# Sparse graph attention: one compact edge list per tile in place of slots per row

**Profiler page.** How to read it: one execution, slowest core, us unless ns; L and a number is a source line. 1 busy time by engine, 2 the same in 40 slices (tenths; PEclk the granted TensorE clock), 3 DMA queues, 4 the chain that set the end, 5 groups by cost and what they waited for, 6 DMA issues and landing times.

```text
span 206.2 us, 2484 instructions; the slowest of 8 cores (202.9 to 206.2 us)
## 1 busy us (share of the span) xinstructions
PE 149.2 (72%) x701; PEld 90.4 (44%) x701; DVE 134.9 (65%) x598; ACT 26.2 (13%) x81; POOL 89.6 (43%) x107
## 2 busy tenths in 40 slices
PE   0799994699335697999970399909996958999500
PEld 0478882277002133875840175303442424486400
DVE  0099999005017359929998797489489789895620
ACT  8000000002010011012003011201211021203200
POOL 8400000000774780786379047368137558513510
PEclk9999999589955588599997579995999999999955
DMA  6999999999999999999999269895530000000010
GB/s 111 266 321 343 332 339 348 335 350 334 351 302 343 315 339 342 333 321 355 312 304 328 80 186 262 297 390 205 133 112 13 26 18 15 26 0 25 22 48 3
DMA packets 10581, 45.81 MB, mean 222 GB/s; under 512 B 2926, under 2 KB 4735, under 8 KB 5568
## 3 DMA queue, kind: packets, MB, share of 16 engines
q1 hardware_dynamic: 7744, 43.52, 63.5%
q0 software_dynamic: 2816, 2.06, 4.3%
HBM read 50.07 MB, written 1.08 MB: 248 GB/s over the span
## 4 chain that ended last, share of the span: by engine, by line
DMA 30%; PE 18%; issue 17%; DVE 14%; POOL 13%; SPq 3%; ACT 1%; POOLq 1%; DVEq 0%
DMA ADJ<-adj 30%; POOL GATH L1081 10%; PE agg_ps L393 6%; PE pk L378 4%; SPq L314 2%; PE wide L361 2%; DVE places L595 2%; DVE Z L796 2%; DVE Y L707 1%; POOL rstd L1103 1%; PE maskT_ps L448 1%; DVE prod L569 1%; PE h_ps L411 1%; PE maskT_ps L452 1%; DVE group_sums L830 1%
## 5 line engine op out<-in xcount | busy, mean ns | idle before, releaser
L1081 POOL DMA_INDIRECT GATH<-x,ids x58 | 62.9, 1085 | 19.6 <-issue 19.6
L378 PE MATMUL pk<-ADJ,D 128*128 128x512 fp8e4 x128 | 40.9, 457 | 16.8 <-DMA ADJ<-adj 13.6
L1069 POOL TENSOR_TENSOR pool_gate<-pool_zero 128x1 f32<-128x1 f32 x9 | 1.7, 194 | 73.7 <-DVE pens L616 73.7
L471 PE MATMUL wide<-X,Z 128*32 128x256 f32 x128 | 31.6, 397 | 0.0
L361 PE MATMUL wide<-X,nth 128*128 128x256 f32 x128 | 29.9, 396 | 0.5 <-DMA X<-x 0.5
L378 PEld LDWEIGHTS pk<-ADJ,D 128*128 128x128 bf16 x128 | 11.8, 106 | 38.4 <-issue 16.5
L361 PEld LDWEIGHTS wide<-X,nth 128*128 128x128 f32 x128 | 25.7, 201 | 5.3 <-issue 1.4
L569 DVE CUSTOM_DVE_ANT_0 prod<-X,wa 128x256 f32<-128x256 f32 x72 | 25.1, 422 | 0.0
L569 DVE CUSTOM_DVE_ANT_0 prod<-GATH,wa 128x256 f32<-128x256 f32 x58 | 20.7, 419 | 3.4 <-DMA GATH<-x,ids 3.4
L471 PEld LDWEIGHTS wide<-X,Z 128*32 128x32 f32 x128 | 13.5, 113 | 15.8 <-issue 5.3
L393 PE MATMUL agg_ps<-diag,GATH 128*128 128x128 f32 x148 | 19.6, 289 | 0.0
(11 more groups left out here) (141 smaller groups left out, 165.5 us busy)
## 6 DMA issues: line engine op xcount, KB each, us to landing
ADJ<-adj SPq DMA_DIRECT2D x31, 1024.0 KB
X<-x SPq DMA_DIRECT2D x8, 1024.0 KB, 17.3
out<-Y SPq DMA_DIRECT2D x8, 128.0 KB
ADJ<-adj SPq DMA_DIRECT2D x2, 512.0 KB, 5.6
GATH<-x,ids POOLq DMA_INDIRECT x58, 2.1
Z<-W_T SPq DMA_DIRECT2D x1, 256.0 KB, 2.8
W_sb<-W SPq DMA_DIRECT2D x1, 256.0 KB, 4.8
a<-attn SPq DMA_DIRECT2D x1, 2.0 KB, 2.8
```

Source lines behind the costliest of these rows:

```text
L378: done = nc.tensor.matmul(pk[t % 2][:], D16[:, k, :], low_bytes[:, 4 * b * BW:4 * (b + 1) * BW:4], start=(k == 0), stop=(k == BLOCKS - 1))
L471: done = nc.tensor.matmul(wide[0:HR, 0:D], Z[:, j, :], X[:, j, :], start=(j == 0), stop=(j == NX - 1))
L1081: pool.indirect_dma_start(out=GATH[:, r, k * D:(k + 1) * D], out_offset=None, in_=x, in_offset=bass.IndirectOffsetOnAxis(ap=ids[:, r, k:k ...
```

**Timings so far.**

- median time (3 runs, 209.39 to 211.39): 209.84 us
- span of the profiled execution, slowest core (the page has no time of its own for it): 206.2 us
- spans of the eight cores: 202.9 to 206.2 us
- mean granted TensorE clock, die 0 / die 1: 0.861 / 0.860 of full speed
- busy: TensorE matmul / VectorE / GpSimd / ScalarE: 72 / 65 / 43 / 13%
- moved by DMA: 45.81 MB

**Computes.**

```python
def gnn(adjacency, features, W, attn):          # adjacency 8192x8192 int32, features 8192x256
    h = features @ W                            # W 256x256
    s1, s2 = h @ attn[:256, 0], h @ attn[256:, 0]
    e = leaky_relu(s1[:, None] + s2[None, :], negative_slope=0.2)
    e = where(adjacency > 0, e, -9e15)
    return elu(softmax(e, axis=1) @ h)
out = layernorm(x + gnn(adj, x, W, attn), axis=-1)
```

**Change tried.** The slots per row are gone. A tile's edges are numbered through: each row's offset is a matmul with a triangular matrix of ones, ScalarE makes for each row a 0/1 range over the list of 256 to 512 places, and matmuls with it put each row's places, score and number beside its edges. 26 gathers of 128 edges each then replace 58. The softmax's maxima and weights are made per edge, and the sum is a matmul of the gathered rows with a weight matrix [edge, row], together with the denominators. Heavy rows of tiles 0 and 1 become a list of their own (32 rows, four gathers), after their places are taken from strips of words; the dense path stays for rows that fit no list. Rows without an edge form a last list of two gathers, finished once the mean of x is known. The x chunks 1 to 7 are loaded after the adjacency, and the mean is made with x as the stationary operand and one column moving. Several tasks move to ScalarE and GpSimd. Every engine's tasks are put in order by tables of planned times in steps of an unnamed unit.

```diff
-KS = (8, 8, 8, 7, 7, 7, 7, 6)
...
+TILE_OF = (0, 1, 2, None, 3, 4, 5, 6, 7, None)
+ITEM_OF = (0, 1, 2, 4, 5, 6, 7, 8)
+SLOT = (0, 1, 2, 9, 3, 4, 5, 6, 7, 8)
+EB = (4, 3, 3, 4, 2, 2, 2, 2, 2, 2)
...
+    LATE = 2
+    LON_EB = EB[LONELY]
...
+            sp.dma_start(X[:, 0:U, :], x_chunks[0]).then_inc(x_loaded[0], 16)
             for q in range(Q):
                 if q >= ADJ_RING:
                     sp.wait_ge(packed, q - ADJ_RING + 1)
-                if q < Q - 1:
-                    sp.dma_start(ADJ[:, q % ADJ_RING, :], adj[q]).then_inc(adj_loaded[q % ADJ_RING], 16)
+                sp.dma_start(ADJ[:, q % ADJ_RING, :], adj[q]).then_inc(adj_loaded[q % ADJ_RING], 16)
+                if q == 3:
+                    sp.dma_start(W_sb[:], W.rearrange("(c p) d -> p c d", p=P)).then_inc(W_loaded, 16)
+            for c in range(1, CHUNKS):
+                if c < CHUNKS - 1:
+                    sp.dma_start(X[:, U * c:U * (c + 1), :], x_chunks[c]).then_inc(x_loaded[c], 16)
                 else:
-                    half = QW // 2
-                    sp.dma_start(ADJ[:, q % ADJ_RING, 0:half], adj[q, :, 0:half])\
-                        .then_inc(adj_loaded[q % ADJ_RING], 16)
-                    sp.dma_start(ADJ[:, q % ADJ_RING, half:], adj[q, :, half:]).then_inc(last_loaded, 16)
-                for t in range(T):
-                    if stored_after(t) == q:
-                        store(t)
-            for t in range(T):
-                if stored_after(t) >= Q:
-                    store(t)
-            for b in range(2):
-                sp.wait_ge(out_stored[b], 16 * (T // 2))
-            sp.wait_ge(rows_stored, 16)
+                    sp.dma_start(X[:, U * c:U * (c + 1) - LATE, :], x_chunks[c, :, 0:U - LATE, :])\
+                        .then_inc(x_loaded[c], 16)
+                    sp.dma_start(X[:, U * (c + 1) - LATE:, :], x_chunks[c, :, U - LATE:, :]).then_inc(x_end_loaded, 16)
...
+            def add_offsets(i):
...
+                nc.tensor.matmul(lists[:, 0:1], before[:], count[:, SLOT[i]:SLOT[i] + 1], start=True, stop=True)\
+                    .then_inc(offset_ready, 1)
...
+            def list_edges(i):
+                pe.wait_ge(ranges_ready, i + 1)
+                if i not in (HEAVY, LONELY):
+                    pe.wait_ge(ids_found, TILE_OF[i] + 1)
+                to = lists_of(i)
+                for k in range(EB[i]):
+                    done = nc.tensor.matmul(to[:, k, :], inside[:, i % RING, k * P:(k + 1) * P], info_of(i),
+                                            start=True, stop=True)
+                done.then_inc(listed_edges, 1)
...
+                for k in range(EB[i]):
+                    done = nc.tensor.matmul(edges[:, k * P:(k + 1) * P],
+                                            zr[:, i % RING, k:k + 1].broadcast_to([P, P]), ident[:],
+                                            start=True, stop=True)
...
+                    for k in range(EB[i]):
+                        nc.tensor.matmul(agg_ps[:, c * n:(c + 1) * n], gath(i, k)[:, c * P:(c + 1) * P],
+                                         weights_of(i, k), start=(k == 0), stop=(k == EB[i] - 1))
+                for k in range(EB[i]):
+                    done = nc.tensor.matmul(agg_ps[0:n, C * P:C * P + 1], weights_of(i, k), ones[:, 0:1],
+                                            start=(k == 0), stop=(k == EB[i] - 1))
...
-            def turn_agg(t):
...
+            def list_heavy():
+                pe.wait_ge(onehot_ready, 1)
+                pe.wait_ge(words_copied, 2)
+                for v in range(STRIPS):
+                    for t in range(2):
+                        nc.tensor.matmul(far_ps[v * HR:(v + 1) * HR, 0:SW], onehot[:, t, :],
+                                         words[:, t, v * SW:(v + 1) * SW], start=(t == 0), stop=(t == 1))
+                for t in range(2):
...
+            def add_to_mean(c, first, last):
+                for j in range(U * c + first, U * c + last):
+                    for o in range(C):
+                        done = nc.tensor.matmul(mean_ps[:, o:o + 1], X[:, j, o * P:(o + 1) * P], nth[:],
+                                                start=(j == 0 and o == 0), stop=(j == NX - 1),
+                                                skip_group_check=True)
...
+            def project_mean():
+                pe.wait_ge(mean_copied, 1)
+                pe.wait_ge(elu_ready, ITEMS - 1)
+                for c in range(C):
+                    done = nc.tensor.matmul(h_ps[:, 0:D], meanT[:, c:c + 1].broadcast_to([P, P]), W_sb[:, c, :],
+                                            start=(c == 0), stop=(c == C - 1))
+                done.then_inc(lone_h_ready, 1)
...
+                for c in at(MEAN_AT, s):
+                    add_chunk(c)
...
+            pe.wait_ge(x_end_loaded, 16)
+            add_to_mean(CHUNKS - 1, U - LATE, U)
+            project_mean()
...
-                if s == MID + LIST_AT:
-                    list_rows(0, MID_TILES)
...
-                    if s == MID + SUM_AT[part]:
-                        dense_sum(0, part)
...
+            def select(i):
+                r, eb, n = i % RING, EB[i], slots_of(i)
+                of = lists_of(i)
+                dve.wait_ge(listed_edges, i + 1)
+                if i >= RING:
+                    dve.wait_ge(weights_ready, i - RING + 1)
+                link(dve.tensor_copy(picked[:, r, 0:eb, :], of[:, :, n:n + 3]))
+                linked()
+                for k in range(eb):
+                    link(dve.scalar_tensor_tensor(out=slots[:, k, 0:n], in0=edge_place[:, k, 0:n],
+                                                  scalar=picked[:, r, k, 0:1], in1=of[:, k, 0:n], op0=ALU.is_equal,
+                                                  op1=ALU.mult, accum_out=idf[:, k:k + 1]))
+                linked()
+                dve.tensor_scalar(ids[:, r, 0:eb], idf[:, 0:eb], -1.0, TO_ID, ALU.mult, ALU.add)\
+                    .then_inc(selected, 1)
...
+            def score_edges(i):
+                r, eb = i % RING, EB[i]
+                dve.wait_ge(gathered[r], gathered_by(i))
+                linked()
+                for k in range(eb):
+                    dot(gath(i, k), 1, picked[:, r, k, 1:2], z[:, k:k + 1])
+                dve.wait_ge(dots, dots_made[0])
+                link(dve.scalar_tensor_tensor(out=leaky[:, 0:eb], in0=z[:, 0:eb], scalar=SLOPE, in1=z[:, 0:eb],
+                                              op0=ALU.mult, op1=ALU.max))
+                linked()
+                dve.scalar_tensor_tensor(out=zr[:, r, 0:eb], in0=picked[:, r, 0:eb, 2], scalar=1.0, in1=leaky[:, 0:eb],
+                                         op0=ALU.min, op1=ALU.mult).then_inc(scores_ready, 1)
...
+                dve.tensor_tensor_reduce(masked[:, 0:w], edges[:, 0:w], outside[:, i % 2, 0:w], 1.0, FLOOR,
+                                         ALU.subtract, ALU.max, peak[:, SLOT[i]:SLOT[i] + 1]).then_inc(maxed, 1)
...
+            def extract_heavy():
+                dve.wait_ge(strips_copied, 1)
+                for j in range(FAR_ROUNDS):
+                    eight = slice(8 * j, 8 * j + 8)
+                    dve.memset(gate[:, 4:5], 0.0)
+                    link(dve.max(far_vals[:, eight], far_words[:, j % 2, :]))
+                    linked()
+                    dve.memset(gate[:, 5:6], 0.0)
+                    link(dve.max_index(far_places[:, eight], far_vals[:, eight], far_words[:, j % 2, :]))
+                    if j + 1 < FAR_ROUNDS:
+                        dve.memset(gate[:, 6:7], 0.0)
+                        link(dve.match_replace(far_words[:, (j + 1) % 2, :], far_vals[:, eight], far_words[:, j % 2, :],
+                                               0.0))
...
+            def add_lonely():
...
+                for k in range(LON_EB):
+                    link(dve.tensor_tensor(lone_y[:, k, :], gath(LONELY, k), lone_h[:], ALU.add))
+                    linked()
+                    link(dve.bn_stats(lone_stats[:, k, :], lone_y[:, k, :]))
+                    linked()
+                    dve.memset(gate[:, 7:8], 0.0)
...
+            def mark_ranges(i):
...
+                act.activation(dist[:, i % 2, 0:w], edge[:, 0:w], ACT.Abs, bias=ncentre[:, n:n + 1])\
+                    .then_inc(distances, 1)
+                act.wait_ge(distances, i + 1)
+                act.activation(outside[:, i % 2, 0:w], dist[:, i % 2, 0:w], ACT.Relu, scale=BIG, bias=nreach[:, n:n + 1])\
+                    .then_inc(bars_ready, 1)
+                act.wait_ge(bars_ready, i + 1)
+                act.activation(inside[:, i % RING, 0:w], outside[:, i % 2, 0:w], ACT.Relu, scale=-1.0,
+                               bias=ones[:, 0:1]).then_inc(ranges_ready, 1)
...
+                for k in range(EB[i]):
+                    done = act.activation(p[:, i % 2, k:k + 1], peaks[:, k:k + 1], ACT.Exp, bias=zr[:, i % RING, k:k + 1],
+                                          scale=-1.0)
```

(243 more changed lines are left out.)

1243 lines of the change are left out of this document (709 added, 534 removed).

**Forecast.** It took the late adjacency stream and the work behind its last pack as the bound: 117 + 38 + 10 = 165 us of span, 169 with 3.6 us from span to median; range 158 to 184 us, 0.95 for faster.

**Effect.** Slower: a run takes 9.2% more time than it did.

The kernel after takes 228.34 us (median of 4 runs, 227.55 to 229.47), the kernel before 209.62 us in the same series: a ratio of 1.0916, 95% interval 1.0843 to 1.0988. It is 19 us slower. (A run in which one die is slower at a lower clock counts in the medians but not in the ratios, so a ratio need not be the quotient of two medians, and the kernel with only the packs put ahead, disturbed so in three of its four runs, is read by its one other run, 237.85 us.) The profiled execution took 228.6 us, its slowest core (core 2) 226.9 us.

A forecast was written before the change was run, and what follows sets the result against it.

The forecast's parts named there:

- 117 us to the last pack: Adjacency stream: 105 us of loading, 4 us of start and 7 us for stalls, last quarter packed at about 117 us.
- 38 for the last tile's chain: Behind the last pack: the last tile's chain, longer in steps but with two gathers instead of six, about 38 us.
- 10 for the rows without edges: End of the kernel: rows without edges end last, with projection, layernorm and two stores, about 10 us.
- 3.6 from span to time: Whole kernel: the median stood 3.6 us above the span before, taking 165 us of span to 169.
- some 30 us, beside the remaining x: Mean behind the last pack: 224 passes at 0.13 us, some 30 us, beside remaining x landing near 140 us.
- a clock at half through the tail: Milder rival, in the tail: half clock doubles the mean's 30 us, to about 190 us, still faster; no separate chance given.
- The 7 us for stalls: Adjacency stream: 7 us allowed for stalls, of the kind the slower stretch before shows.
- VectorE would be relieved: VectorE: loses 64 scores of keys, about 22 us of 25.1.
- 48 us were forecast from the last pack to the end of the span: Tail behind the last pack: 38 us for the last tile's chain plus 10 us for rows without edges.
- 34.9 MB: Adjacency stream: data to load before the last pack, 34.9 MB at 333 GB/s, taking 105 us.
- the fallback to the dense path: Rival: a core has rows fitting no list, the dense path runs uncovered, about 235 us; 0.04 for slower.
- the gathers shrank: GpSimd: loses 32 of 58 gathers, about 35 us of 62.9.

The follow-up runs named there:

- run 45: Not a run's number: "in the run 45 us of passes" means the run of the kernel after the whole change, 228.34 us, with 45 us of the mean's passes.

**Why the prediction was wrong.**

The forecast was 169 us with 0.95 for faster; measured were 228.34 us, slower than before by a factor of 1.0916. The sum was 117 us to the last pack, 38 for the last tile's chain, 10 for the rows without edges, and 3.6 from span to time. Of the 59 us by which it fell short, 21.7 went when the mean was made with x as the moving operand again, 20.6 more when nothing waited for the gathers' landing, and 17 remain.

**The main cause of the slower time is the mean with x stationary, at half TensorE's clock, behind the last pack.** In this form each 128x128 block of x is the stationary operand and the vector of 1/N the one moving column; x is taken in eight chunks, and chunks 1 to 7 stand behind the last pack. The forecast gave their 224 passes "some 30 us, beside the remaining x", and did not put them in the sum. Both parts of that step failed.

- Size: the passes cost 45 us on the chain. Chunk 0 of the mean, which ran earlier, took 4.13 us on the slowest core (granted clock 0.94 from 100 to 108 us) and 3.71 us on cores 4 to 6, where the clock stood at 1.00 throughout; those behind the last pack took 6.8 us each as long as the clock stood at 0.50. With x moving and the vector of 1/N stationary a chunk took 3.70 us at the full clock. So at the full clock the two forms cost the same, 26 us for seven chunks. The clock is the difference.
- Clock: twice on the slowest core a chunk in the one-column form began at a clock of 1.00, and both times the clock fell to 0.50 within it, with no gap in the records: at 107.0 us in chunk 0 (103.9 to 108.1 us) and at 189.0 us in the chunk from 186.4 us. With x moving it rose to 1.00 within the first chunk behind the last pack and stood there from 160 to 180 us. So the wait before the last pack began the half clock, and the form kept it.
- Place: from 143.8 to 212 us TensorE had no gap, and each piece of the mean stood in front of a tile's matmuls in its fixed order. These ran at half the clock too: eight aggregation matmuls took 2.05 us in place of 1.05.
- Shown by: with x moving again and nothing else changed the kernel took 206.66 us, 21.7 us less, and the ratio to before went from 1.0916 to 0.9872, with intervals that do not overlap. With the mean's sums over chunks 1 to 7 left out it took 207.54 us.

The forecast did name "a clock at half through the tail" as a milder rival, with 190 us, and still faster than before. That clock came, and the 21 us that the rival added to 169 are near the 21.7 us measured, but in part by luck: it had 60 us of passes take the place of the last tile's 38, and in the run 45 us of passes stood between the tiles' matmuls. The time came out 38 us above that rival, because the sum below it was short elsewhere.

**The second step that failed is the end of the adjacency: 117 us were forecast, and the last quarter was packed at 142.3 us.** The 7 us for stalls were the mis-sized term: the end came 25 us later than forecast. The DMA fell to 219 GB/s between 80 and 100 us. The forecast looked for the cause of such stretches in busy engines, and rightly counted that VectorE would be relieved (from 134.9 to 73.0 us). It left out a latency: a gather that is issued while the adjacency streams lands about 7.4 us later (median; 5.1 to 8.0). The kernel before had such a latency too and hid it. Its timeline shows the last gather of the first tile and the first score made from that tile's rows, which waited until 8.2 us after the gather's record ended:

```profile
61.17 1.00 POOL L1081 DMA_INDIRECT GATH<-x,ids  x1 [0.31 <-issue]
...
70.40 0.42 DVE L569 CUSTOM_DVE_ANT_0 prod<-GATH,wa 128x256 f32<-128x256 f32 x1 [3.41 <-DMA GATH<-x,ids]
```

The step table before put the scores six steps behind the gathers, a step being a quarter of a tile, and VectorE waited 3.4 us in all. In the kernel after the same stretch, from the end of a list's last gather record (99.9 us) to its first score (108.1 us), is as long. (The page before gives a median of 2.1 us to landing, but its trace has landings only for gathers issued after 155 us, when the adjacency had been loaded.) The table after puts the scores 28 of its 605 steps behind the first gathers (20 to 57 for the other lists) and TensorE's spread of the first scores 9 steps later, so VectorE waits 40.2 us for landings, TensorE 25.4 us for VectorE, and packs stand behind that and hold the ring of five adjacency buffers. With every wait for a landing taken away, on top of the mean with x moving, the kernel took 186.02 us instead of 206.66, and the DMA ran at 326 GB/s between 80 and 100 us. (With x stationary this was not run, so what the landings cost there is not shown.) Putting TensorE's packs 40 steps ahead instead made the kernel slower (237.85 us): the last pack came 7 to 8 us earlier on four cores, but the tiles' matmuls then waited behind packs. Gathers whose rows were dropped still landed after 6.5 us (with x moving, where they took 7.1 us with their rows), so the data is not what takes most of the time.

**The tail was mis-sized last.** 48 us were forecast from the last pack to the end of the span. Measured were 85 us. With x moving alone 59 us remain (from 145.3 to 204.0), and with the waits for landings gone too, 55 us (from 130.1 to 184.7), so this term was at least 7 us short and the mean's form is 26 us of the 85.

**What is open.** Without the waits for landings the last pack still ended at 130.1 us on the slowest core, 13 us after the forecast 117. A part of that is probably the DMA's: on core 1 of that run the last pack began at 122.4 us and waited 0.2 us for its data, though the DMA had moved 292 to 332 GB/s in every stretch from 10 us on, 37.7 MB by then. The forecast had 34.9 MB and no term for the gathers, whose queue moved 2.57 MB. The rest is open; TensorE on the slowest core was busy without a gap from 122 to 130 us, at a mean clock of 0.82.

What was right: the fallback to the dense path did not occur (the trace has no record of it on any core), the gathers shrank to 27.4 us of GpSimd, and the adjacency ended earlier than before, by 20 us. These 20 us were more than paid back by a tail that grew by 41.

With x moving the clock fits a rule of the Trainium skill, "TensorE: Matmul & The Clock Gate", section "Part 1: The HAM clock gate": "the default state is throttled, and activity releases the throttle." The trace agrees there in both directions (down in a wait of 4.48 us, up in the first chunk of the mean). In the kernel after it does not: records without a gap for 68 us left the clock at 0.50 in all but some 3.5 us, so a busy time of 20.00 in 20 us does not show that the clock will rise; the granted clock has to be read beside it.

**What to carry to other kernels.**

A matmul's price has two sides: what it costs, and what it does to the clock of everything around it. Before a reduction is turned so that it moves one column at a time, read the granted clock of the stretch where it will stand, and price it and its neighbours at that clock. When a schedule is rewritten from slack to planned times, list the latencies that the old slack hid (here 7 us from a gather's issue to its landing under a full stream), since the old profile shows nearly no waiting for them.

**What the runs showed of the hardware.**

- TensorE's records can lie without a gap for 68 us with a granted clock of 0.50 in all but some 3.5 us of them: float32 passes with a 128x128 stationary operand and one moving column took 0.21 us each there (6.83 us for 32), and 0.12 us at the full clock (3.71 us for 32). In the same place passes with 256 moving columns brought the clock to 1.00.
- The clock can fall from 1.00 to 0.50 with no idle time before it: on the slowest core it did so in the midst of such one-column passes at 107.0 and at 189.0 us.
- An indirect gather of 128 rows lands 7.7 us (median) after issue while 1 MB loads run, and 2.8 us after issue once they have ended. The lines are of the kernel with the mean's sums left out, for the gathers before 130 us and those after 155 us:

```profile
DMA to landing us min/median/max: 4.6/7.7/9.0
...
DMA to landing us min/median/max: 2.3/2.8/3.0
```

  Dropping its rows takes away under 1 us. The Trainium skill, "DMA: Bandwidth & Descriptors", section "Issuing engines are not separate DMA queues", says that transfers started by the scalar, sync or gpsimd engine all run on the same 16 DMA engines and interleave. The trace agrees: the gathers' latency more than doubles (2.8 to 7.7 us) while another engine's transfers run.
- With the one-column sums removed TensorE's clock stayed at 0.50 to 0.59 through the tail, so leaving work out gained no more than replacing it by work that raises the clock (207.54 against 206.66 us).
